# Transposing the embeddings through a scratch tensor in device memory instead of on TensorE

**Profile.** The page is one execution under the profiler, slowest core; times in us unless marked ns, Lnnn a source line. Parts: engine busy times, 40 slices in busy tenths (PEclk is TensorE's granted clock), DMA queues, the critical chain, the costliest instruction groups (busy, mean ns, idle before and its releaser), DMA issues.

```text
span 268.9 us, 4383 instructions
## 1 busy us (share of the span) xinstructions
PE 218.1 (81%) x1598; PEld 149.2 (55%) x1598; DVE 171.7 (64%) x278; ACT 126.6 (47%) x223; POOL 94.7 (35%) x84
## 2 busy tenths in 40 slices
PE   0029793767989968798978989987999969999996
PEld 0029283724547653367665556674556654488872
DVE  0579936479885466986258787256887303998170
ACT  1693301311377544354655345746333459990032
POOL 4787877779887777871000000000000000000000
PEclk9999866877999968999795999795999986999999
DMA  6920000277772477770177761067669910000000
GB/s 167 322 70 9 9 6 9 45 227 219 218 219 58 112 209 211 222 213 20 37 221 222 214 212 48 20 211 218 223 214 252 312 43 0 2 0 0 2 0 0
DMA packets 22215, 33.74 MB, mean 125 GB/s; under 512 B 4587, under 2 KB 7915, under 8 KB 22070
## 3 DMA queue, kind: packets, MB, share of 16 engines
q1 hardware_dynamic: 19638, 32.85, 39.8%
q0 software_dynamic: 2560, 0.66, 2.6%
HBM read 7.94 MB, written 0.00 MB: 30 GB/s over the span
## 4 chain that ended last, share of the span: by engine, by line
PE 41%; SPq 23%; DMA 13%; ACT 9%; DVE 7%; issue 5%; ACTq 0%; DVEq 0%
SPq L294 13%; SPq L285 10%; DMA pairs<-periodic 10%; PE bank L694 5%; PE bank L763 5%; ACT periodic L556 5%; PE bank L821 4%; DMA g_sb<-small_tables 4%; PE bank L742 3%; DVE pairs L367 2%; PE bank L828 2%; PE bank L826 2%; PE bank L827 2%; PE bank L703 2%; PE bank L721 2%
## 5 line engine op out<-in xcount | busy, mean ns | idle before, releaser
L319 POOL DMA_INDIRECT emb<-tbl,ids_sb x80 | 94.5, 1181 | 26.9 <-issue 23.5
L367 DVE TENSOR_TENSOR pairs<-pairs,left 117x512 f32<-117x512 f32 x96 | 63.6, 690 | 19.2 <-DMA pairs<-periodic 18.7
L694 PE MATMUL bank<-pairs,w_sb 117*128 117x512 f32 (+1 forms) x128 | 67.0, 668 | 6.3 <-DVE pairs L367 6.3
L566 ACT CAST z_high<-pairs 117x512 fp32r<-117x512 f32 x48 | 27.1, 625 | 49.8 <-PE bank L705 28.6
L694 PEld LDWEIGHTS bank<-pairs,w_sb 117*128 117x128 f32 (+1 forms) x128 | 26.2, 216 | 35.6 <-issue 28.2
L373 DVE TENSOR_TENSOR z_low<-pairs,z_high 117x512 fp32r<-117x512 f32 x48 | 30.3, 685 | 18.2 <-ACT z_high L566 18.2
L763 PE MATMUL bank<-g_sb,pairs 128*128 128x64 bf16 (+1 forms) x456 | 18.7, 213 | 18.8 <-DVE g_sb L415 18.8
L588 ACT COPY g_sb<-bank 128x320 f32<-128x320 f32 (+1 forms) x64 | 22.6, 439 | 16.5 <-PE bank L742 16.5
L763 PEld LDWEIGHTS bank<-g_sb,pairs 128*128 128x128 bf16 x456 | 18.5, 110 | 20.3 <-issue 18.8
L742 PE MATMUL bank<-x_diag,x_t 32*128 32x80 f32 x512 | 21.9, 317 | 8.1 <-ACT g_sb L588 7.4
L703 PE MATMUL bank<-z_high,w_low 117*128 117x512 f32 x48 | 24.5, 511 | 4.3 <-DVE z_low L373 4.3
(11 more groups left out here) (70 smaller groups left out, 257.3 us busy)
## 6 DMA issues: line engine op xcount, KB each, us to landing
pairs<-periodic SPq DMA_DIRECT2D x80, 234.0 KB
left<-periodic SPq DMA_DIRECT2D x48, 78.0 KB
pairs<-periodic SPq DMA_DIRECT2D x16, 156.0 KB
emb<-tbl,ids_sb POOLq DMA_INDIRECT x80, 2.8
g_sb<-low_ids SPq DMA_DIRECT2D x1, 1216.0 KB, 6.5
pairs<-wt SPq DMA_DIRECT2D x2, 512.0 KB, 7.0
g_sb<-small_tables SPq DMA_DIRECT2D x1, 704.0 KB, 7.9
pairs<-w SPq DMA_DIRECT2D x1, 704.0 KB, 12.2
```

What stands on the lines that cost most here:

```text
L319: pool.indirect_dma_start(out=emb[:, t, f, :], out_offset=None, in_=tables[f], in_offset=bass.IndirectOffsetOnAxis(ap=ids_sb[:, t, f:f + 1 ...
L367: nc.vector.tensor_tensor(z, b, a, ALU.mult).then_inc(s_z[c], 1)
L566: nc.scalar.copy(z_high[:, i, :], pairs[0:ROWS, c, k, :]).then_inc(s_z_high, 1)
L694: nc.tensor.matmul(ps_x1[s][:, :], w0_sb[0:rows, k, :], pairs[0:rows, c, k, :], start=k == WHOLE[0], stop=False)
```

**Old kernel.**

| | us |
|---|---|
| median of 3 runs | 274.31 (269.67 to 275.93) |
| profiled execution, its own time | 270.72 |
| its span | 268.9 |
| TensorE busy | 218.1 (81%) |
| VectorE busy | 171.7 (64%) |
| ScalarE busy | 126.6 (47%) |
| GpSimd busy | 94.7 (35%) |
| granted TensorE clock, mean | 0.898 |
| hardware DMA queue | 19638 packets, 32.85 MB, 39.8% of 16 engines |

**Task.**

```python
def _cin(inputs, weights):            # inputs (512, 39, 16)
    X0 = inputs
    Xi = inputs
    res = []
    for W in weights:                 # W0 (39*39, 128), W1 (39*128, 128)
        mi = Xi.shape[1]
        z = jnp.einsum('bmd,bnd->bdmn', X0, Xi)
        z = z.reshape(z.shape[0], z.shape[1], M0 * mi)
        Xi = jnp.einsum('bdp,po->bod', z, W)
        res.append(Xi)
    return jnp.sum(jnp.concatenate(res, axis=1), axis=-1)

e = jnp.stack([tbl_0[ids[:, 0]], ..., tbl_38[ids[:, 38]]], axis=1)
z = _cin(e, [W0, W1])
h = jnp.concatenate([z, dense_ctx], axis=1)
h = jnp.maximum(h @ W_top1 + b_top1, 0.0)
h = jnp.maximum(h @ W_top2 + b_top2, 0.0)
y = h @ W_top3
```

**Change tried.** The wrapped copies, TensorE's transposes of the inputs and `periodic` are gone. A tile of embeddings is written field by field into `x_rows`, a tensor in device memory with 58 rows (39 fields and the first 19 again), in four transfers whose contiguous run is the 16 floats (64 bytes) of one field of one batch row. Each chunk is read back in nine transfers of 2 KB rows: three left factors, three transfers of shifts 0 to 2, three of shifts 3 to 6 (one of them three wide). Shift 0 now is a transfer too. The next tile's scatters stand behind the replicas of the present tile on SyncE, and its replicas wait until they have landed. VectorE multiplies three and four shifts in one instruction, the split shifts are 0 to 2, ScalarE and VectorE take high and low parts in one instruction each, `z_high` has two buffers, and the loops over tiles are unrolled.

```diff
-SPLIT = [3, 4, 5]
+SPLIT = [0, 1, 2]
 WHOLE = [k for k in range(KT) if k not in SPLIT]
 ROWS = SHIFTS * FIELDS
 LAST_ROWS = 2 * FIELDS
-PERIODIC = ROWS + KT - 1
+X_ROWS = FIELDS + KT * SHIFTS - 2
 GB = 128 // DIM
 GROUPS = CB // GB
 STRIPS = 4
...
-        emb_wrap = sb("emb_wrap", [TILE, PERIODIC, DIM])
-        periodic_at = next_at()
-        periodic = sb("periodic", [PERIODIC, CHUNKS, CB, DIM])
+
+        x_rows = nc.dram_tensor("x_rows", (TILES, X_ROWS, TILE, DIM), fp32).ap()
+        left_at = next_at()
         left = sb("left", [128, CHUNKS, CB, DIM])
         pairs_at = next_at()
         pairs = sb("pairs", [128, CHUNKS, KT, COLS])
 
-        z_high = sb("z_high", [ROWS, len(SPLIT), COLS], fp32r)
+        z_high = sb("z_high", [ROWS, 2, len(SPLIT), COLS], fp32r)
         z_low = sb_over("z_low", pairs_at, [128, CHUNKS, KT, COLS], fp32r)
...
-            def replicas(t, first):
-
-                transposed = 1 if first else sp.to_reg(t + 1)
-                used = None if first else sp.to_reg(t)
-                read = [None if first else sp.to_reg(CHUNKS * (t - 1) + c + 1) for c in range(CHUNKS)]
+            def scatter(t, row, first, end):
+
+                sp.dma_start(x_rows[t, row:row + end - first, :, :].rearrange("f b d -> b f d"),
+                             emb[:, t, first:end, :]).then_inc(s_scattered[t], 16)
+
+            def scatter_small(t):
+
+                sp.wait_ge(s_small, 2 * (t + 1))
+                scatter(t, 0, 0, SMALL)
+                scatter(t, FIELDS, 0, X_ROWS - FIELDS)
+
+            def scatter_large(t):
+
+                sp.wait_ge(s_rows[t], 16 * (LATE - SMALL))
+                scatter(t, SMALL, SMALL, LATE)
+                sp.wait_ge(s_late_rows[t], 16 * (FIELDS - LATE))
+                scatter(t, LATE, LATE, FIELDS)
+
+            def replicas(n):
+
+                t, c = n // CHUNKS, n % CHUNKS
+                if c == 0:
+                    sp.wait_ge(s_scattered[t], 16 * 4)
+                if n < CHUNKS:
+                    sp.wait_ge(s_small, 2 * (c + 1))
+                    sp.wait_ge(s_blank, 1)
+                else:
+                    sp.wait_ge(s_l1, n - CHUNKS + 1)
+                    sp.wait_ge(s_xt, n - CHUNKS + 1)
+                at = x_rows[t, 0, c * CB:(c + 1) * CB, :].rearrange("b d -> (b d)")
+                row = TILE * DIM
+                for j in range(SHIFTS):
+                    src = bass.AP(at.tensor, at.offset, [[row, FIELDS], [1, COLS]])
+                    dst = left[j * FIELDS:(j + 1) * FIELDS, c, :, :].rearrange("p b d -> p (b d)")
+                    sp.dma_start(dst, src).then_inc(s_left[c], 16)
+                for ks, landed in ((SPLIT, s_first_pairs), (WHOLE, s_rest_pairs)):
+                    for j in range(SHIFTS):
+                        k = ks[0]
+                        shifts = len(ks) if j < SHIFTS - 1 or ks == SPLIT else len(ks) - 1
+                        src = bass.AP(at.tensor, at.offset + (KT * j + k) * row,
+                                      [[row, FIELDS], [row, shifts], [1, COLS]])
+                        sp.dma_start(pairs[j * FIELDS:(j + 1) * FIELDS, c, k:k + shifts, :],
+                                     src).then_inc(landed[c], 16)
+
+            scatter_small(0)
+            scatter_large(0)
+            scatter_small(1)
+            for n in range(CHUNKS):
+                replicas(n)
+            for t in range(1, TILES):
+                if t >= 2:
+                    scatter_small(t)
+                scatter_large(t)
                 for c in range(CHUNKS):
-                    if c == 0:
-                        for q in range(QUARTERS):
-                            sp.wait_ge(s_periodic[q], transposed)
-                    if not first:
-                        sp.wait_ge(s_xt, read[c])
-                    for j in range(SHIFTS):
-                        start = (FIELDS - KT * j) % FIELDS
-                        sp.dma_start(left[j * FIELDS:(j + 1) * FIELDS, c, :, :],
-                                     periodic[start:start + FIELDS, c, :, :]).then_inc(s_left[c], 16)
-                    if not first:
-                        sp.wait_ge(s_l1[c], used)
-                    else:
-                        sp.wait_ge(s_small, 2 * (c + 1))
-                    for k in range(1, KT):
-                        rows = rows_of(k)
-                        src = periodic[k:k + rows, c, :, :].rearrange("p b d -> p (b d)")
-                        sp.dma_start(pairs[0:rows, c, k, :], src).then_inc(s_shift[c][k], 16)
-
-            replicas(0, True)
-            with sp.Fori(1, TILES) as t:
-                replicas(t, False)
+                    replicas(CHUNKS * t + c)
...
-            def wrap_first():
-
-                src = emb[:, 0, :, :]
-                dve.wait_ge(s_small, 2)
-                for r in range(0, PERIODIC, FIELDS):
-                    n = min(SMALL, PERIODIC - r)
-                    nc.vector.tensor_copy(emb_wrap[:, r:r + n, :], src[:, 0:n, :]).then_inc(s_wrap, 1)
-                dve.wait_ge(s_rows[0], 16 * (LATE - SMALL))
-                dve.wait_ge(s_late_rows[0], 16 * (FIELDS - LATE))
-                for r in range(0, ROWS, FIELDS):
-                    nc.vector.tensor_copy(emb_wrap[:, r + SMALL:r + FIELDS, :], src[:, SMALL:, :]).then_inc(s_wrap, 1)
-
-            def wrap_late(t):
-
-                dve.wait_ge(s_gathered_late, t)
-
-                dve.wait_ge(s_wrap, WRAPS * t + 4)
-                for r in range(0, ROWS, FIELDS):
-                    nc.vector.tensor_copy(
-                        emb_wrap[:, r + LATE:r + FIELDS, :],
-                        emb[:, bass.ds(t, 1), LATE:, :].rearrange("p a f d -> p (a f) d")).then_inc(s_wrap, 1)
-
-            def products(t, c, first, tiles=range(KT)):
-                for k in tiles:
-                    a = left[0:rows_of(k), c, :, :].rearrange("p b d -> p (b d)")
-                    z = b = pairs[0:rows_of(k), c, k, :]
-                    if k == 0:
-                        dve.wait_ge(s_left[c], 16 * SHIFTS * (t + 1))
-                        if not first:
-                            dve.wait_ge(s_l1[c], t)
-                        b = periodic[0:ROWS, c, :, :].rearrange("p b d -> p (b d)")
-                    else:
-                        dve.wait_ge(s_shift[c][k], 16 * (t + 1))
-                    nc.vector.tensor_tensor(z, b, a, ALU.mult).then_inc(s_z[c], 1)
-
-            def low_parts(t, c):
-
-                for i, k in enumerate(SPLIT):
-                    dve.wait_ge(s_z_high, len(SPLIT) * (CHUNKS * t + c) + i + 1)
-                    nc.vector.tensor_tensor(z_low[0:ROWS, c, k, :], pairs[0:ROWS, c, k, :],
-                                            z_high[:, i, :].bitcast(fp32), ALU.subtract).then_inc(s_z_low[c], 1)
-
-            def diagonal(t, c, first):
-
-                n = CHUNKS * t + c
+            def products(n):
+
+                t, c = n // CHUNKS, n % CHUNKS
+                a = left[0:ROWS, c, None, :, :].rearrange("p a b d -> p a (b d)")
+                dve.wait_ge(s_left[c], 16 * SHIFTS * (t + 1))
+                for ks, landed, done in ((SPLIT, s_first_pairs, s_z_first), (WHOLE, s_rest_pairs, s_z_rest)):
+                    dve.wait_ge(landed[c], 16 * SHIFTS * (t + 1))
+                    z = pairs[0:ROWS, c, ks[0]:ks[-1] + 1, :]
+                    nc.vector.tensor_tensor(z, z, a.broadcast_to([ROWS, len(ks), COLS]), ALU.mult).then_inc(done, 1)
+
+            def low_parts(n):
+
+                c = n % CHUNKS
+                ks = slice(SPLIT[0], SPLIT[-1] + 1)
+                dve.wait_ge(s_z_high, n + 1)
+                nc.vector.tensor_tensor(z_low[0:ROWS, c, ks, :], pairs[0:ROWS, c, ks, :],
+                                        z_high[:, n % 2, :, :].bitcast(fp32), ALU.subtract).then_inc(s_z_low, 1)
+
+            def diagonal(n):
+
                 dve.wait_ge(s_xt, n + 1)
-                if not first or c >= 2:
+                if n >= 2:
                     for r in range(STRIPS):
                         dve.wait_ge(s_g[r], n - 1)
                 src = ps_x0t[:, 0:GROUPS * FIELDS].rearrange("p (g m) -> p g m", g=GROUPS)
                 nc.vector.tensor_tensor(
-                    x0_diag[:, c % 2, :, 0:FIELDS, :],
+                    x0_diag[:, n % 2, :, 0:FIELDS, :],
                     src[:, :, :, None].broadcast_to([128, GROUPS, FIELDS, SB]),
                     diag[:, None, None, :].broadcast_to([128, GROUPS, FIELDS, SB]), ALU.mult).then_inc(s_diag, 1)
 
+            nc.vector.memset(pairs[64:128, :, KT - 1, :], 0.0).then_inc(s_blank, 1)
 
...
-            products(0, 0, True)
+            products(0)
             dve.wait_ge(s_w0_high, 1)
             nc.vector.tensor_tensor(w0_low[:, SPLIT[0]:SPLIT[-1] + 1, :], w0_sb[:, SPLIT[0]:SPLIT[-1] + 1, :],
                                     w0_high[:, :, :].bitcast(fp32), ALU.subtract).then_inc(s_w0_sum, 1)
-            low_parts(0, 0)
-            products(0, 1, True)
```

(269 more changed lines are left out.)

43 lines of the change are left out of this document (14 added, 29 removed).

**Estimate beforehand.** The prediction took replica supply, not arithmetic, as the bound: tiles of 29 + 16 = 45 us against 41, supply ending some 5 us later, 3 us given back by lighter arithmetic, so 274.3 + 2 = 276 us, range 248 to 304.

**After the run.** Run time went up by 7.1%.

The changed kernel takes 290.41 us (median of 4, 289.63 to 291.35) against 273.52 for the kernel before: ratio 1.071, 95% interval 1.059 to 1.083, or 16.9 us more between the medians. The ratios here are of the faster runs alone, which stood at 271.2 us for the kernel before (so 19.2 us by them), while the differences in us are between medians of all runs. TensorE, VectorE and ScalarE all do less (204.3, 158.7 and 104.9 us against 218.1, 171.7 and 126.6), and the span is 20 us longer.

A forecast was written before the change was run, and what follows sets the result against it.

The forecast's parts named there:

- a chance of 0.44 for slower: Whole kernel: the odds given were faster 0.34, within 2% 0.22, slower 0.44.
- The kernel is bound by the supply of replicas: Where the change acts, mainly the middle tiles: replica supply, not arithmetic, sets the pace; a tile lasts 41.35 us.
- A tile is about 29 + 16 = 45 us against 41: Each tile after the change: about 29 us of replica read-back plus 16 us of scatter and landing, against 41 before.
- The floor of 0.8 us an issue: SyncE in a middle tile: 36 transfers at about 0.8 us each, some 29 us, not removed by the change.
- The 29 us of the read-back: Replicas of a tile: 7.2 MB at 19 GB/s an engine, on 13 or so engines, cost about 29 us.
- 29 ns a piece, 13.5 us a tile for the scatter, 2.5 us to land: Scatter ahead of a tile's replicas: 7,424 pieces of 64 bytes at 29 ns over 16 engines, 13.5 us, plus 2.5 landing.
- supply ends some 5 us later than before: Sum over all tiles: the last replicas are supplied some 5 us later than in the kernel before.
- partly done: Tile 1's scatter, ahead of tile 0's replicas: already partly done by the time tile 0 starts; no size given.
- Lighter arithmetic after the last landing gives back 3 us: After the last replicas land: lighter arithmetic recovers 3 us of the later supply.
- near 50 us as before: Tile 0: starts near 50 us, unchanged, despite its small scatters and tile 1's scatter ahead of its replicas.
- The way to the other side: Scatter pieces cost about a third and hide behind four loaded chunks; tiles take VectorE's 32 us, ending near 248; faster 0.34.

**Why the prediction was right on the side, and too small.**

**The main cause.** In both kernels the supply of replicas, the shifted copies of the fields that VectorE multiplies, is the path, and the change puts more into it than it takes out. It adds the scatter, and it adds shift 0, which VectorE used to read in place. With only tile 0 scattered the changed kernel took 260.1 us instead of 290.4, 30.3 less; with shift 0 alone not moved it took 267.7, 22.7 less. Either one by itself turns a loss against 273.5 us into a gain. From the other end, the transfer of shift 0 added to the kernel before took it from 273.5 to 288.1 us, though there as a tenth issue for each chunk, which the changed kernel does not have. The source in device memory adds some 14 us by the kernel before reading from there (28.7 us less 14.7 for an extra copy), later landings and a slower TensorE included. These prices were taken one at a time and in two kernels, and need not add up. The loss is only 16.9 us because the hand-over of the single buffer, TensorE's transposes, the wrapped copies and fewer, larger instructions give much of it back; that is what the balance leaves, and the gains were not run one by one.

**How much was luck.** 276 us was forecast, as good as no change, and 290.4 came. That the side was right rests on a chance of 0.44 for slower, the highest of the three, and not on the sum. The range of 248 to 304 was wide enough to take in a gain of a tenth and a loss of a tenth. The number for a tile was right with two errors in it that cancelled, as shown below. The bytes were 2.4% low throughout: a row is 2,048 bytes, so a chunk is 1.84 MB after and 1.60 before, not 1.79 and 1.56.

**"The kernel is bound by the supply of replicas": right.** The products wait 89.3 us for their transfers in the changed kernel. VectorE, ScalarE and TensorE lost 13, 22 and 14 us of busy time, and the kernel got slower.

**"A tile is about 29 + 16 = 45 us against 41": right in size.** From the first issue of tile 1 to that of tile 2 were 47.6 us, then 44.7. The terms were right for partly wrong reasons. The floor of 0.8 us an issue held for transfers from SBUF to SBUF alone: from device memory an issue took 0.30 to 0.37 us on an empty queue, and SyncE then waited for the DMA engines. The 29 us of the read-back measured 31.7, with some 2 us of it spent on a wait for TensorE to free a buffer, which the sum did not have.

**"29 ns a piece, 13.5 us a tile for the scatter, 2.5 us to land": too dear for the piece, near for the sum.** With only tile 0 scattered the queue had 22,464 packets less and its engines were busy 18.5 us less, all sixteen taken together (54.9% of 289.1 us against 54.9% of 255.3), which makes 13 ns a piece, not 29. But the four scatters behind tile 2 held SyncE for 9.9 us, with replicas still in front of them, and their landing for another 3.0, and no replicas can be issued meanwhile: 12.9 us, and 15.5 behind tile 1, of 16 forecast. With runs of 448 to 1216 bytes instead of 64 these two stretches still took 10.0 and 14.3 us, and the kernel 278.2 us, 12.2 less; so the pieces are 12 us of the scatter's 30, and the rest is its bytes, its landing and the wait for what stands in front of it. With the same scatters issued in the middle of a tile the kernel took 282.5 us (one run 277.1), 8 us less or more: their place is a cost of its own, and the forecast put them on the queue without asking what they queue behind.

**The term that was mis-sized: the sum over tiles, "supply ends some 5 us later than before".** The last product ended 20.3 us later (206.5 to 226.8). With 4 us a tile for three tile lengths the text's own numbers gave 12 us, and 7 of them were dropped because tile 1's scatter would be "partly done". It wasn't: tiles 0, 1 and 2 lost 4.6, 4.5 and 4.4 us. And the last tile, where neither kernel has a hand-over behind it, was given no loss at all. It took 38.3 us against 30.2 from first to last product, twice the loss of a middle tile. Two things meet there: the plain cost of the read-back, which no hand-over covers, and the first weights of layer two, issued right behind the last replicas. With them on the queue the last chunk took 12.1 us, where the last chunk of tiles 1 and 2 took 8.6 and 7.5, so up to 3.5 to 4.6 of the 8.1 us may be theirs; no run moved them.

**"Lighter arithmetic after the last landing gives back 3 us": wrong.** From the end of the last product to the end of the span took 62.4 us before and 62.3 us after.

**The start "near 50 us as before": right in effect.** SyncE issued tile 0's replicas at 38.0 us, 11.5 earlier, but tile 1's small scatter stood in front of them, and the first product began at 53.7 us instead of 55.0.

**The way to the other side** needed the scatter to hide behind four loaded chunks. It would have ended near 248 us. With the scatter gone but for tile 0 the kernel still took 260.1 us, a chunk every 8.5 us with the DMA engines 83 to 85% busy, where VectorE's 32 us a tile would be 8. The queue had little room to hide anything in, and in that run SyncE waited another 39.4 us for TensorE to free buffers.

**What to carry to other kernels.**

Where transfers feed the products and the products wait for them, a copy that an engine could have read in place is paid for in full: count bytes and issues of the supply before counting what the engines save. A write that the next reads wait for costs the drain of all that stands before it in the queue, however large its pieces: ask where it stands, not only what it weighs. Sum a loss for each tile, the last one too, and look at what is issued right behind it. A long issue can be a floor or a full queue; the first issue after a pause tells them apart.

**What the runs showed of the hardware.**

- The two ends of a transfer decide what an issue costs. Transfers of 39 to 117 rows from SBUF to SBUF held SyncE for at least 0.74 to 0.76 us each, from device memory to SBUF for 0.30 to 0.37 us on an empty queue. From SBUF to device memory it was as short: 0.36 us at least for a scatter, 0.24 us for the one copy. An engine at work moved 19.8 GB/s from SBUF and 17.6 GB/s from device memory, in rows of 2 KB.
- One copy of 123 partitions by 8 KB, 1 MB, to device memory took 14.7 us. The queue between 53 and 66 us of that run:

```profile
q1 hardware_dynamic: 120, 0.96, 17.8%
```

  17.8% of 16 engines is 2.85 engines. The Trainium skill, page "DMA: Bandwidth & Descriptors", section "Why a DMA increments its semaphore by 16 and not by 1", says that a copy runs on the largest number of engines up to 16 that divides the slowest dimension of both sides, which is 3 for 123; the trace agrees, with 2.85. By the same rule a transfer of 39 or 117 rows would run on 13, or 0.81 of 16; the stretches without a scatter showed 0.83 to 0.85, more than that, so for these the runs here leave it open.
